# The recurrence of a state-space layer: states by eights per channel half, outputs in the idle half of PSUM, states broadcast singly, the first four during the preparation

## The chip, the cores and the metric

The kernel runs on one core of a Trainium2 chip. The metric is the device time of one execution in microseconds (us), lower being better. The kernel before takes 2307.43 us, the median of 3 runs (2304.76 to 2310.21).

## What is computed

The program is a small network of two layers on an input of 4 sequences of 1024 tokens with 128 channels. Each layer has an attention-like part and a feed-forward part, with adaptive layer norms around them. Only the attention-like part of layer 0 is touched here. It is a state-space layer with 256 inner channels and 16 states:

```python
xz = x @ in_proj_w + in_proj_b;  xc, z = split(xz)
xc = silu(causal_conv4(xc) + conv_b)
delta_s, B, u = split(xc @ x_proj_w + x_proj_b)       # 16, 16, 256 columns
delta = softplus(delta_s @ dt_proj_w + dt_proj_b)
A = -[1 .. 16]
# for each of 256 channels and 16 states, over the 1024 tokens:
h[t] = exp(delta[t] * A[n]) * h[t-1] + delta[t] * B[t, n] * u[t]
y = sum over n of h + u * D
out = (y * silu(z)) @ out_proj_w + out_proj_b
```

The value `delta * u` is called w in the kernel. B depends on the token and the state but not on the channel.

## The kernel before, in words

Channels lie on the 128 partitions and tokens along the free dimension, so the 256 inner channels are two channel halves c = 0 and 1, and each sequence b (0 to 3, called a batch here) is 1024 columns.

**The preparation** (`mamba_inputs`, L241) goes through 8 tiles of 512 tokens and writes u, delta, w and the gate zs to SBUF. TensorE projects the normalized input `h` (L282); the 16 rows of B for each tile go from SBUF to a DRAM scratch (`B_dram`, L429) on SyncE's queue, since they have to come back spread over all partitions. The tile of `h` is read for the last time by L282 of tile 7, two tiles ahead of the B rows of that tile. A barrier of all engines ends the preparation.

**The recurrence** (`mamba_scan`, L434) is 4 batches of 32 units. A unit is one state n and one channel half c, on 128 partitions x 1024 tokens, and each engine does one step of it, in the same order of units:

- SyncE loads B of four states at once, spread over all partitions, to one of the two halves of `Bb` (L493): 2048 KB per load, 16 loads. A half is loaded again when GpSimd has done the eight units that read it.
- ScalarE computes the decay exp(-(n+1) delta) to one of two PSUM buffers, `ring` (L502), once the scan that read this buffer is over.
- GpSimd multiplies w by B to one of three SBUF buffers, `inp` (L517), once the scan three units back is over.
- VectorE scans (L545) decay and input to one of two SBUF buffers, `st`. It waits for the decay, for the input, and for TensorE to have summed the state of two units back.
- TensorE adds the state to `p_y` in PSUM by two matmuls against the identity (L581). Ahead of the first state of each channel half it starts the sum with u times the diagonal of D (L577, two matmuls).

The units of a batch are ordered by fours: states 0 to 3 of half 0, the same of half 1, states 4 to 7 of half 0, and so on. So both halves of `p_y` are in use until the end of a batch: half 0 is complete with unit 27 and half 1 with unit 31. VectorE multiplies each by its gate (`gated`, L528): half 0 behind unit 30, half 1 behind unit 2 of the next batch. The first states of the next batch, at units 0 and 4, overwrite a half of `p_y`, and wait for its gating.

The output projection of a batch (`project`, L563, four matmuls) goes to a place in `ring`, in the stream of decays: it takes the turn between units 7 and 8 of the next batch. TensorE issues it as a block behind its sum of unit 6. VectorE adds it to x (`add_output`, L535) behind the scan of unit 7, and ScalarE may fill that place again only then. After the last batch the gating, the projection and the addition run one after the other over the full 1024 columns.

PSUM has no room beside these: `p_y` takes 4 banks and `ring` 4. TensorE waits for `out_w` (L569), loaded at the start of the recurrence, ahead of everything.

The memory of `h` is given back after the preparation (`ah_`) and used again by the buffers of the recurrence.

Of the kernel before, what the change touches and what calls it, by code (L numbers as in the profile page):

```python
# [17 lines left out]
ALU = mybir.AluOpType  # L18
# [6 lines left out]
P = 128  # L25
# [6 lines left out]
NS = 16  # L32
EPS = 1e-5
# [207 lines left out]
def mamba_inputs(nc, tag, W, h, u, delta, w, zs, B_dram, one_col):  # L241
# [4 lines left out]
    with PhaseMemory(nc, tag) as m:  # L246
# [28 lines left out]
        with nc.Block() as block:  # L275
# [158 lines left out]
def mamba_scan(nc, tag, W, x, u, delta, w, zs, B_dram, ident, mod):  # L434

    NG = 4
    CH = NS // NG
# [4 lines left out]
    PROJECT_AFTER = 7  # L442
    with PhaseMemory(nc, tag) as m:
        Bb = m.sb("Bb", [P, 2, NG, L])
# [7 lines left out]
        B_in = [m.sem(f"B_in{k}") for k in range(2)]  # L452
# [13 lines left out]
        def place(b, k):  # L466

            return U * b + k + b - (1 if k <= PROJECT_AFTER and b > 0 else 0)

        def place_out(b):  # L470

            return place(b + 1, PROJECT_AFTER) + 1 if b < NB - 1 else place(b, U - 1) + 1

        outs = {place_out(b): b for b in range(NB)}
        scans = {place(b, k): U * b + k for b in range(NB) for k in range(U)}

        def wait_ring(eng, at):

            if at - ND in outs:
                eng.wait_ge(add_done, outs[at - ND] + 1)  # L480
            elif at >= ND:
                eng.wait_ge(st_done, scans[at - ND] + 1)

        with nc.Block() as block:
            @block.sync
            def _(sp):
                sp.dma_start(out_w[:, :, :], W["out_w"]).then_inc(out_w_in, 16)
                for b in range(NB):
                    for q in range(CH):
                        n = CH * b + q  # L490
                        if n >= 2:
                            sp.wait_ge(inp_done, 8 * (n - 1))
                        sp.dma_start(Bb[:, q % 2, :, :], B_dram[q * NG:(q + 1) * NG, b * L:(b + 1) * L].partition_broadcast(P)  # L493
                                     ).then_inc(B_in[q % 2], 16)

            @block.scalar
            def _(act):
                nc.scalar.preload_act_table_set(LN_EXP)
                for b in range(NB):
                    for k, (q, c, n, i) in enumerate(units):  # L500
                        wait_ring(act, place(b, k))
                        nc.scalar.activation(ring[place(b, k) % ND][:, :], delta[:, c, b * L:(b + 1) * L], ACT.Exp,  # L502
# [7 lines left out]
            def _(pool):  # L510
                for b in range(NB):
                    for k, (q, c, n, i) in enumerate(units):
# [4 lines left out]
                        nc.gpsimd.tensor_tensor(inp[:, at % NI, :], w[:, c, b * L:(b + 1) * L], Bb[:, q % 2, i, :], ALU.mult).then_inc(inp_done, 1)  # L517

            @block.vector
            def _(dve):  # L520
# [4 lines left out]
                def gated(b, c):  # L525

                    dve.wait_ge(sum_done, U * b + 28 + 4 * c)
# [3 lines left out]
                def add_output(b):  # L531
# [3 lines left out]
                    nc.vector.scalar_tensor_tensor(out=xt, in0=ring[place_out(b) % ND][:, :], scalar=mod[:, 2, b:b + 1], in1=xt,  # L535
                                                   op0=ALU.mult, op1=ALU.add).then_inc(add_done, 1)

                for b in range(NB):
                    for k in range(U):
# [5 lines left out]
                        nc.vector.tensor_tensor_scan(st[:, at % NT, :], ring[place(b, k) % ND][:, :], inp[:, at % NI, :], 0.0,  # L545
                                                     ALU.mult, ALU.add).then_inc(st_done, 1)
                        if k == 2 and b > 0:
                            gated(b - 1, 1)
                        if k == PROJECT_AFTER and b > 0:
                            add_output(b - 1)  # L550
                        if k == 30:
                            gated(b, 0)
                gated(NB - 1, 1)
                add_output(NB - 1)

            @block.tensor
            def _(pe):
                def project(b):
                    pe.wait_ge(y_done, 2 * b + 2)
                    wait_ring(pe, place_out(b))  # L560
                    for a in range(2):
                        for c in range(2):
                            last = nc.tensor.matmul(ring[place_out(b) % ND][:, a * TILE:(a + 1) * TILE], out_w[:, c, :],  # L563
                                                    zs[:, c, b * L + a * TILE:b * L + (a + 1) * TILE],
                                                    start=c == 0, stop=c == 1)
                    last.then_inc(o_done, 1)

                pe.wait_ge(init_done, 2)
                pe.wait_ge(out_w_in, 16)  # L569
                for b in range(NB):  # L570
                    for k, (q, c, n, i) in enumerate(units):
# [12 lines left out]
                        if k == PROJECT_AFTER - 1 and b > 0:  # L584
                            project(b - 1)
# [1961 lines left out]
```

## Time and profile before

| what | us |
|---|---|
| median of the runs | 2307.43 |
| the profiled execution, its own time | 2310.93 |
| its span in the profile | 2309.2 |
| first input product of the recurrence (GpSimd) starts | 160.7 |
| last addition of the recurrence (VectorE) ends | 488.6 |
| VectorE busy between 162 and 482 us | 297.4 of 320 |
| GpSimd busy between 162 and 482 us | 294.8 of 320 |
| TensorE busy between 162 and 482 us | 273.2 of 320 |
| granted clock of TensorE, whole program | 0.942 |

The recurrence with its start is about a seventh of the span. The program's phases follow one another with barriers between them. The three busy times between 162 and 482 us are those of the recurrence alone.

### The profile page before, as it was taken

The numbers are of one execution on the slowest core, as the hardware profiler recorded it, in microseconds if no ns is written. First come the engines' busy times: TensorE is split into PE (matmuls) and PEld (weight loads), VectorE is DVE, ScalarE is ACT, GpSimd is POOL, SyncE is SP. The second block draws the span as 40 slices with busy tenths as digits, with TensorE's granted clock in tenths as the row PEclk, the third lists the DMA queues.
The fourth block names the chain that finished last, engine by engine and source line by source line (L and its number), as shares of the span: only waits on it lengthen the run. The fifth ranks groups of instructions, "written<-read, shape, count | busy, mean of one in ns | idle before, by whom it ended". The sixth has DMA issues, their size and how long they took to land. (4 is left out here: it accounts for less than half of the span.)

```text
span 2309.2 us, 41607 instructions
## 1 busy us (share of the span) xinstructions
PE 2001.2 (87%) x14076; PEld 1258.2 (54%) x14076; DVE 1693.7 (73%) x4335; ACT 1307.8 (57%) x2668; POOL 979.0 (42%) x879
## 2 busy tenths in 40 slices
PE   6958888876999999749999977989898799899886
PEld 3313333325777777337777735656565566556554
DVE  3639999965888888548888946686676866766766
ACT  4944344443666665314445445775777566857765
POOL 0349899823000000434445424454353544544534
PEclk9979999986999999869999998999999989999998
DMA  1023333212112110362220011101000011011000
GB/s 64 4 77 109 109 110 109 73 74 76 37 37 74 37 37 0 140 201 49 56 56 27 19 69 44 36 2 35 17 20 29 1 45 35 2 35 36 2 1 37
DMA packets 43761, 116.69 MB, mean 51 GB/s; under 512 B 4648, under 2 KB 13632, under 8 KB 41088
## 3 DMA queue, kind: packets, MB, share of 16 engines
q1 hardware_dynamic: 43552, 114.06, 16.3%
q8 instruction: 113, 1.85, 0.3%
q14 instruction: 96, 0.79, 0.1%
HBM read 82.71 MB, written 16.12 MB: 43 GB/s over the span
## 5 line engine op out<-in xcount | busy, mean ns | idle before, releaser
L517 POOL TENSOR_TENSOR ms_inp<-a_w,ms_Bb 128x1024 f32<-128x1024 f32 x128 | 296.0, 2344 | 30.4 <-DVE ms_st L545 19.6
L545 DVE TENSOR_TENSOR_SCAN ms_st<-ms_ring,ms_inp 128x1024 f32<-128x1024 f32 x128 | 286.6, 2279 | 21.1 <-POOL ms_inp L517 11.4
L581 PE MATMUL ms_p_y<-ms_st,k_consts 128*128 128x512 f32 x512 | 252.8, 619 | 52.3 <-DVE ms_st L545 52.3
L1732 ACT ACTIVATE at_sqq<-at_sqk,at_nb,at_rnq 128x128 f32<-128x128 f32 x512 | 247.6, 486 | 16.8 <-DVE at_nb L1839 14.9
L809 ACT ACTIVATE mo_hid<-mo_p_up,b_gw 128x512 f32<-128x512 f32 x256 | 170.0, 694 | 130.9 <-PE mo_p_up L93 130.4
L1798 DVE SCALAR_TENSOR_TENSOR at_oT<-at_bank,d_dv,d_tables 128x512 f32<-128x512 f32 x256 | 180.9, 747 | 82.4 <-ACT at_sqq L1692 43.3
L502 ACT ACTIVATE ms_ring<-a_delta 128x1024 f32<-128x1024 f32 x128 | 131.8, 1030 | 187.5 <-DVE ms_st L545 176.8
L1920 POOL TENSOR_TENSOR at_sqq<-at_sqq,at_rs 128x256 f32<-128x256 f32 x256 | 162.2, 648 | 154.1 <-DVE at_rs L1847 152.0
L1293 ACT ACTIVATE ba_pT<-ba_p_t 128x512 f32<-128x512 f32 x240 | 133.3, 597 | 163.5 <-PE ba_p_t L1177 161.6
L1144 POOL TENSOR_SCALAR_AFFINE_SELECT ba_pT<-ba_pT 128x512 f32<-128x512 f32 x224 | 138.4, 635 | 170.7 <-ACT ba_pT L1293 169.4
L581 PEld LDWEIGHTS ms_p_y<-ms_st,k_consts 128*128 128x128 f32 x512 | 89.0, 191 | 214.9 <-DVE ms_st L545 144.3
L86 DVE TENSOR_TENSOR mo_hid_lo<-mo_hid,mo_hid_hi 128x512 fp32r<-128x512 f32 x256 | 173.7, 691 | 14.7 <-ACT mo_hid_hi L813 9.6
L1915 POOL TENSOR_TENSOR at_q<-at_oT 128x512 f32<-128x512 f32 x64 | 101.8, 1590 | 188.6 <-DVE at_oT L1798 187.5
L1311 DVE CUSTOM_DVE_ANT_0 ba_dump<-ba_p_s,c_cm,ba_gmin 128x256 f32<-128x256 f32 x384 | 162.4, 479 | 23.4 <-PE ba_p_s L1159 22.4
L2313 POOL MEMSET c_kst<- 128x1024 f32 x8 | 7.3, 949 | 391.7 <-POOLq L2336 391.7
L1602 PE MATMUL at_bank<-k_consts,at_sqq 128*128 128x128 f32 x512 | 113.9, 319 | 39.3 <-POOL at_sqq L1920 35.4
L93 PE MATMUL at_bank<-at_sh_hi,d_qk_w_hi 128*128 128x512 f32 x256 | 125.0, 488 | 17.3 <-DVE at_oT L1798 17.3
L1159 PE MATMUL ba_p_s<-c_kst,c_qx 128*128 128x256 f32 (+1 forms) x512 | 120.3, 324 | 21.4 <-DVE ba_mask_r L81 15.9
L1830 DVE CUSTOM_DVE_ANT_0 at_sqk<-at_bank,d_masks 128x128 f32<-128x128 f32 x512 | 117.9, 287 | 13.4 <-PE at_bank L1584 12.0
L1159 PEld LDWEIGHTS ba_p_s<-c_kst,c_qx 128*128 128x128 f32 x512 | 87.1, 200 | 58.2 <-DVE ba_nmx L1311 23.2
L93 PE MATMUL mo_p_up<-mo_h_hi,b_w_hi 128*128 128x512 f32 x256 | 102.5, 400 | 5.5 <-DVE mo_h_lo L86 5.5
L1602 PEld LDWEIGHTS at_bank<-k_consts,at_sqq 128*128 128x128 f32 x512 | 56.9, 152 | 89.8 <-issue 45.3
(259 smaller groups left out, 5125.3 us busy)
## 6 DMA issues: line engine op xcount, KB each, us to landing
ms_Bb<-B_scratch SPq DMA_DIRECT2D x16, 2048.0 KB
mo_wb<-w_scratch SPq DMA_DIRECT2D x8, 2048.0 KB
at_v_mid<-at_v SPq DMA_DIRECT2D x24, 512.0 KB, 4.4
qk_scratch<-rq_hi SPq DMA_DIRECT2D x32, 256.0 KB, 4.5
c_kst<-qk_scratch SPq DMA_DIRECT2D x16, 416.0 KB
c_qx<-qk_scratch SPq DMA_DIRECT2D x64, 104.0 KB
bw_w_full<-in_W SPq DMA_DIRECT2D x2, 2048.0 KB
qk_scratch<-rq_lo SPq DMA_DIRECT2D x16, 256.0 KB, 4.7
```

What stands on the lines that cost most here:

```text
L86: return engine.tensor_tensor(lo.bitcast(F32R), full, hi, ALU.subtract)
L93: last = nc.tensor.matmul(out, w[i].bitcast(F32R), x[j].bitcast(F32R), start=start and n == 0, stop=stop and n == 2)
L517: nc.gpsimd.tensor_tensor(inp[:, at % NI, :], w[:, c, b * L:(b + 1) * L], Bb[:, q % 2, i, :], ALU.mult).then_inc(inp_done, 1)
L545: nc.vector.tensor_tensor_scan(st[:, at % NT, :], ring[place(b, k) % ND][:, :], inp[:, at % NI, :], 0.0, ALU.mult, ALU.add).then_inc(st_do ...
L581: last = nc.tensor.matmul(p_y[:, c, a, :], ident, st[:, at % NT, a * TILE:(a + 1) * TILE], start=False, stop=n == NS - 1)
L809: nc.scalar.activation(hid[:, i, :], p_up[:, i, :], ACT.Gelu_apprx_tanh, bias=bias).then_inc(gelu_done, 1)
L1159: last = nc.tensor.matmul(p_s[:, e, G % 2 * W2:G % 2 * W2 + k1 - k0], qx[:, slot, 4 * G + s, c0:c0 + QT].bitcast(F32R), kst[:, g // NI8 % ...
L1311: nc.vector.tensor_tensor_reduce(dump[:, u % 2, 0:width], p_s[:, G // 2, G % 2 * W2:G % 2 * W2 + width], mask_s[:, 1 if g % NI8 == 1 else ...
L1602: return nc.tensor.transpose(to[:, c * QT:(c + 1) * QT], block, ident)
L1732: nc.scalar.activation(pr[:, H % RP, c, :], ms[:, H % 2, c, :], ACT.Exp, bias=nb[:, H % 2, c:c + 1], scale=rnq[:, i, 4 * hf + c:4 * hf + c ...
L1798: last = nc.vector.scalar_tensor_tensor(out=turned[:, u % 2, a, :], in0=bank[2 * a + u % 2][:, :], scalar=W["scales"][:, 2 * z + a:2 * z + ...
L1920: nc.gpsimd.tensor_tensor(part, part, rs[:, H % 2, 2 * p:2 * p + 2].unsqueeze(2).to_broadcast([P, 2, QT]), ALU.mult).then_inc(pn_done, 1)
```

## The change

The functions `mamba_inputs` and `mamba_scan` change. The DMAs that spread B carry one state (512 KB) instead of four, to one of 8 slots; four slots lie in the memory of `h`, which is kept for this, and four in a new buffer. States 0 to 3 of batch 0 are loaded by SyncE during the preparation, two after its write of tile 5 and two after that of tile 6. The units of a batch are ordered by eights: states 0 to 7 of half 0, the same of half 1, states 8 to 15 of half 0, the same of half 1. Half 1 of `p_y` is thereby free for the first eight units of a batch, and the projection goes there instead of `ring`, one matmul behind each of the sums of units 3 to 6. The gating of half 1 moves from behind unit 2 to behind unit 1 of the next batch, that of half 0 from behind unit 30 to behind unit 25. The wait of TensorE for `out_w` moves to the first projection. The end of the last batch runs in two halves of 512 columns.

```diff
+AHEAD = 4
@@ mamba_inputs, SyncE
                         sp.dma_start(B_dram[:, cols(2 * p + j)], dsB[16:32, j, :]).then_inc(B_out[j], 16)
+                        t = 2 * p + j
+                        if t in (5, 6):
+                            n0 = 2 * (t - 5)
+                            sp.wait_ge(in_done, 16 * (t - 4))
+                            for z in range(2):
+                                sp.wait_ge(B_out[z], 32)
+                            for n in (n0, n0 + 1):
+                                sp.dma_start(h[:, n * L:(n + 1) * L], state_rows(B_dram, n, 0)).then_inc(B_in[n], 16)
+def state_rows(B_dram, n, b):
+    return B_dram[n:n + 1, b * L:(b + 1) * L].partition_broadcast(P)
@@ mamba_scan
-        Bb = m.sb("Bb", [P, 2, NG, L])
+        B_rest = m.sb("B_rest", [P, SLOTS - AHEAD, L])
-        units = [(q, c, q * NG + i, i) for q in range(CH) for c in range(2) for i in range(NG)]
+        units = [(SLOTS * e + i, c) for e in range(NS // SLOTS) for c in range(2) for i in range(SLOTS)]
+        def last_use(i):
+            b, n = divmod(i, NS)
+            return U * b + units.index((n, 1))
+        def row(n):
+            s = n % SLOTS
+            return B_first[:, s * L:(s + 1) * L] if s < AHEAD else B_rest[:, s - AHEAD, :]
@@ SyncE
-                sp.dma_start(out_w[:, :, :], W["out_w"]).then_inc(out_w_in, 16)
-                        if n >= 2:
-                            sp.wait_ge(inp_done, 8 * (n - 1))
-                        sp.dma_start(Bb[:, q % 2, :, :], B_dram[q * NG:(q + 1) * NG, b * L:(b + 1) * L].partition_broadcast(P)
-                                     ).then_inc(B_in[q % 2], 16)
+                for i in range(AHEAD, NB * NS):
+                    b, n = divmod(i, NS)
+                    if i >= SLOTS:
+                        sp.wait_ge(inp_done, last_use(i - SLOTS) + 1)
+                    sp.dma_start(row(n), state_rows(B_dram, n, b)).then_inc(B_in[n % SLOTS], 16)
+                    if i == SLOTS - 1:
+                        sp.dma_start(out_w[:, :, :], W["out_w"]).then_inc(out_w_in, 16)
@@ ScalarE
-                        wait_ring(act, place(b, k))
+                        if at >= ND:
+                            act.wait_ge(st_done, at - ND + 1)
@@ GpSimd
-                        pool.wait_ge(B_in[q % 2], 32 * b + 16 * (q // 2) + 16)
+                        pool.wait_ge(B_in[n % SLOTS], 16 * ((NS * b + n) // SLOTS + 1))
@@ VectorE
-                    nc.vector.scalar_tensor_tensor(out=xt, in0=ring[place_out(b) % ND][:, :], scalar=mod[:, 2, b:b + 1], in1=xt,
-                                                   op0=ALU.mult, op1=ALU.add).then_inc(add_done, 1)
+                    nc.vector.scalar_tensor_tensor(out=xt, in0=p_y[:, 1, :, :].rearrange("q a n -> q (a n)"),
+                                                   scalar=mod[:, 2, b:b + 1], in1=xt, op0=ALU.mult, op1=ALU.add
+                                                   ).then_inc(add_done, 1)
-                        if k == 2 and b > 0:
+                        if k == 1 and b > 0:
                             gated(b - 1, 1)
-                        if k == PROJECT_AFTER and b > 0:
+                        if k == 7 and b > 0:
                             add_output(b - 1)
-                        if k == 30:
+                        if k == 25:
                             gated(b, 0)
-                gated(NB - 1, 1)
-                add_output(NB - 1)
+                dve.wait_ge(sum_done, U * NB)
+                for a in range(2):
+                    nc.vector.tensor_tensor(zs[:, 1, at], p_y[:, 1, a, :], zs[:, 1, at], ALU.mult).then_inc(tail_y, 1)
+                for a in range(2):
+                    dve.wait_ge(tail_o, a + 1)
+                    nc.vector.scalar_tensor_tensor(out=x[:, at], in0=p_y[:, 1, a, :], ...).then_inc(add_done, 1)
@@ TensorE
-                pe.wait_ge(out_w_in, 16)
                         if n == 0:
                             if b > 0:
-                                pe.wait_ge(y_done, 2 * b + c - 1)
+                                if c == 0:
+                                    pe.wait_ge(y_done, 2 * b - 1)
+                                else:
+                                    pe.wait_ge(add_done, b)
-                        if k == PROJECT_AFTER - 1 and b > 0:
-                            project(b - 1)
-                project(NB - 1)
+                        if b > 0 and 3 <= k < 7:
+                            if k == 3:
+                                pe.wait_ge(out_w_in, 16)
+                                pe.wait_ge(y_done, 2 * b)
+                            mm = project(b - 1, (k - 3) // 2, (k - 3) % 2)
+                            if k == 6:
+                                mm.then_inc(o_done, 1)
+                pe.wait_ge(y_done, 2 * NB - 1)
+                for a in range(2):
+                    pe.wait_ge(tail_y, a + 1)
+                    project(NB - 1, a, 0)
+                    project(NB - 1, a, 1).then_inc(tail_o, 1)
```

## Rows read from the trace of the kernel before

**Rows 1.** The page, part 1: busy time and share of each engine.

```profile
PE 2001.2 (87%) x14076; PEld 1258.2 (54%) x14076; DVE 1693.7 (73%) x4335; ACT 1307.8 (57%) x2668; POOL 979.0 (42%) x879
```

**Rows 2.** Groups by line, 150 to 490 us: busy, mean ns | idle before, releasers.

```profile
L517 POOL TENSOR_TENSOR ms_inp<-a_w,ms_Bb 128x1024 f32<-128x1024 f32 x128 | 296.0, 2344 | 30.4 <-DVE ms_st L545 19.6 <-DMA ms_Bb<-B_scratch 10.7
L545 DVE TENSOR_TENSOR_SCAN ms_st<-ms_ring,ms_inp 128x1024 f32<-128x1024 f32 x128 | 286.6, 2279 | 21.1 <-POOL ms_inp L517 11.4 <-ACT ms_ring L502 8.0 <-PE ms_p_y L581 1.7
```

**Rows 3.** Waits, 150 to 490 us: who waited for whom, total us, times, longest.

```profile
DVE k_x L535 <- PE ms_ring L563: 13.8, 4, 3.8
...
POOL ms_inp L517 <- DMA ms_Bb<-B_scratch: 10.7, 1, 10.7
DVE ms_st L545 <- ACT ms_ring L502: 8.0, 7, 1.1
...
DVE ms_st L545 <- PE ms_p_y L581: 1.7, 1, 1.7
```

**Rows 4.** Timeline of VectorE: start, duration, line, count, [idle before, releaser].

```profile
163.16 4.59 DVE L545 TENSOR_TENSOR_SCAN ms_st<-ms_ring,ms_inp 128x1024 f32<-128x1024 f32 x2 [11.43 <-POOL ms_inp L517]
...
235.28 1.20 DVE L528 TENSOR_TENSOR a_zs<-ms_p_y,a_zs 128x1024 f32<-128x1024 f32 x1
236.40 6.75 DVE L545 TENSOR_TENSOR_SCAN ms_st<-ms_ring,ms_inp 128x1024 f32<-128x1024 f32 x3
244.28 2.29 DVE L545 TENSOR_TENSOR_SCAN ms_st<-ms_ring,ms_inp 128x1024 f32<-128x1024 f32 x1 [1.14 <-ACT ms_ring L502]
...
263.29 1.28 DVE L535 SCALAR_TENSOR_TENSOR k_x<-ms_ring,k_mod,k_x 128x1024 f32<-128x1024 f32 x1 [3.33 <-PE ms_ring L563]
264.49 51.38 DVE L545 TENSOR_TENSOR_SCAN ms_st<-ms_ring,ms_inp 128x1024 f32<-128x1024 f32 x23
315.79 1.20 DVE L528 TENSOR_TENSOR a_zs<-ms_p_y,a_zs 128x1024 f32<-128x1024 f32 x1
...
477.94 2.28 DVE L545 TENSOR_TENSOR_SCAN ms_st<-ms_ring,ms_inp 128x1024 f32<-128x1024 f32 x1
482.29 1.22 DVE L528 TENSOR_TENSOR a_zs<-ms_p_y,a_zs 128x1024 f32<-128x1024 f32 x1 [2.08 <-PE ms_p_y L581]
487.31 1.28 DVE L535 SCALAR_TENSOR_TENSOR k_x<-ms_ring,k_mod,k_x 128x1024 f32<-128x1024 f32 x1 [3.79 <-PE ms_ring L563]
```

**Rows 5.** Timeline of GpSimd.

```profile
160.72 20.77 POOL L517 TENSOR_TENSOR ms_inp<-a_w,ms_Bb 128x1024 f32<-128x1024 f32 x9 [10.68 <-DMA ms_Bb<-B_scratch]
181.94 67.14 POOL L517 TENSOR_TENSOR ms_inp<-a_w,ms_Bb 128x1024 f32<-128x1024 f32 x29 [0.45 <-DVE ms_st L545]
```

**Rows 6.** Timeline of all engines around the start of the recurrence.

```profile
134.18 0.30 SPq L429 DMA_DIRECT2D B_scratch<-mi_dsB  x1
...
150.84 1.28 ACT L498 ACT_TABLE_LOAD   x1 [5.64 <-PEq L50]
...
151.24 0.98 SPq L493 DMA_DIRECT2D ms_Bb<-B_scratch  x2
...
153.09 3.39 PE L577 MATMUL ms_p_y<-a_u,ms_diag_D 128*128 128x512 f32 x4 [13.10 <-DMA ms_out_w<-in_out_w]
```

**Rows 7.** Timeline of all engines around the first change of batch.

```profile
238.73 1.98 PE L581 MATMUL ms_p_y<-ms_st,k_consts 128*128 128x512 f32 x4 [1.33 <-DVE ms_st L545]
...
240.55 1.88 PE L577 MATMUL ms_p_y<-a_u,ms_diag_D 128*128 128x512 f32 x4
...
259.66 3.60 PE L563 MATMUL ms_ring<-a_zs,ms_out_w 128*128 128x512 f32 x8
```

**Rows 8.** Windows of 1 us: busy by engine, granted clock, DMA share, GB/s.

```profile
156.00:157.00 1.00, 0.48 (x1) 0.00 (x0) 0.00 (x0) 0.00 (x0) 0.00 (x0) 1.00 1.00 311
```

**Rows 9.** Timeline around tiles 5 and 6 of the preparation.

```profile
112.37 10.98 SPq L429 DMA_DIRECT2D B_scratch<-mi_dsB  x2
```

**Rows 10.** DMA issues: engine, count, KB each, median us from issue to landing.

```profile
at_v_mid<-at_v SPq DMA_DIRECT2D x24, 512.0 KB, 4.4
```

**Rows 11.** One line (L216) of the next layer norm: ns min/median/max, first and last start.

```profile
L216 DVE TENSOR_TENSOR ln_xn<-ln_cen,ln_rstd x8: 691/692/692, 500.2 to 513.4; 128x512 f32<-128x512 f32 x8
```

More of the change, by code:

```diff
@@ L462, in mamba_scan @@
         add_done = m.sem("add_done")
-        units = [(q, c, q * NG + i, i) for q in range(CH) for c in range(2) for i in range(NG)]
[L466 to L482, printed above, removed]
+        tail_y = m.sem("tail_y")
+        tail_o = m.sem("tail_o")
+        units = [(SLOTS * e + i, c) for e in range(NS // SLOTS) for c in range(2) for i in range(SLOTS)]
[5 more added lines that the diff above has]
+            return B_first[:, s * L:(s + 1) * L] if s < AHEAD else B_rest[:, s - AHEAD, :]
         with nc.Block() as block:
@@ L499, in _ @@
                 for b in range(NB):
-                    for k, (q, c, n, i) in enumerate(units):
-                        wait_ring(act, place(b, k))
-                        nc.scalar.activation(ring[place(b, k) % ND][:, :], delta[:, c, b * L:(b + 1) * L], ACT.Exp,
+                    for k, (n, c) in enumerate(units):
+                        at = U * b + k
+                        if at >= ND:
+                            act.wait_ge(st_done, at - ND + 1)
+                        nc.scalar.activation(ring[at % ND][:, :], delta[:, c, b * L:(b + 1) * L], ACT.Exp,
                                              scale=-float(n + 1)).then_inc(dec_done, 1)
@@ L525, in gated @@
                 def gated(b, c):
-                    dve.wait_ge(sum_done, U * b + 28 + 4 * c)
+                    dve.wait_ge(sum_done, U * b + units.index((NS - 1, c)) + 1)
                     nc.vector.tensor_tensor(zs[:, c, b * L:(b + 1) * L], p_y[:, c, :, :].rearrange("q a n -> q (a n)"),
@@ L556, in _, with project @@
+                dve.wait_ge(xb_done, NB)
+                for a in range(2):
+                    at = slice(last * L + a * TILE, last * L + (a + 1) * TILE)
+                    dve.wait_ge(tail_o, a + 1)
+                    nc.vector.scalar_tensor_tensor(out=x[:, at], in0=p_y[:, 1, a, :], scalar=mod[:, 2, last:last + 1], in1=x[:, at],
+                                                   op0=ALU.mult, op1=ALU.add).then_inc(add_done, 1)
             @block.tensor
             def _(pe):
[L558 to L566, printed above, removed]
+                def project(b, a, c):
+                    at = b * L + a * TILE
+                    return nc.tensor.matmul(p_y[:, 1, a, :], out_w[:, c, :], zs[:, c, at:at + TILE], start=c == 0, stop=c == 1)
@@ L568, in _ @@
                 pe.wait_ge(init_done, 2)
-                pe.wait_ge(out_w_in, 16)
                 for b in range(NB):
-                    for k, (q, c, n, i) in enumerate(units):
+                    for k, (n, c) in enumerate(units):
                         at = U * b + k
@@ L2256, in build @@
             B_dram = nc.dram_tensor("B_scratch", [NS, T], F32, kind="Internal").ap()
-            with PhaseMemory(nc, "ah_") as ah:
-                h = ah.sb("h", [P, T])
-                wait_for(nc, x_loaded, 48)
-                layernorm(nc, "ln1_", x, h, center, mean, eps_col[:, :], mod0[:, 1, :], mod0[:, 0, :])
-                wait_for(nc, w_loaded, 48)
-                mamba_inputs(nc, "mi_", W, h, u, delta, w, zs, B_dram, one_col[:, :])
-            mamba_scan(nc, "ms_", W, x, u, delta, w, zs, B_dram, ident, mod0)
+            h = a.sb("h", [P, T])
+            B_in = [a.sem(f"B_in{n}") for n in range(8)]
+            wait_for(nc, x_loaded, 48)
+            layernorm(nc, "ln1_", x, h, center, mean, eps_col[:, :], mod0[:, 1, :], mod0[:, 0, :])
+            wait_for(nc, w_loaded, 48)
+            mamba_inputs(nc, "mi_", W, h, u, delta, w, zs, B_dram, B_in, one_col[:, :])
+            mamba_scan(nc, "ms_", W, x, u, delta, w, zs, B_dram, h, B_in, ident, mod0)
         with PhaseMemory(nc, "b_") as b:
```

20 lines of the change are left out of this document (8 added, 12 removed).

## The prediction, made before the changed kernel was run

> **What bounds the kernel now.** I read the page first: TensorE is busy 87% of the span [rows 1], but that is a mean over phases with different limits. The phase that changes has to be read by itself. The groups by line for 150 to 490 us [rows 2] show two engines nearly full: GpSimd with 128 products of 2344 ns and VectorE with 128 scans of 2279 ns. In the timeline instructions overlap a little at their ends, so the pace is what counts. VectorE: 23 scans from 264.49 to 315.79, 2.23 us each [rows 4]. GpSimd: 29 products in 67.14 us, so 28 steps in 64.80, 2.31 each [rows 5]. VectorE also gates (pace 236.40 - 235.28 = 1.12) and adds (264.49 - 263.29 = 1.20). A batch without any stall would be 32 x 2.23 + 2 x 1.12 + 1.20 = 74.8 us on VectorE and 32 x 2.31 = 74.0 on GpSimd. The batches do repeat every 315.79 - 235.28 = 80.5 us [rows 4]. So 5.7 us of each are stalls of VectorE, and the waits name them [rows 3]: 4 waits of the addition for the projection (13.8 us, 3.33 each but the last) and 7 short waits of the scan (8.0 us, 1.14 each). GpSimd's own idle time is mostly that its three buffers are full, so VectorE with its waits sets the end.
>
> The short waits are put down to ScalarE, but the order shows TensorE behind them. At 238.73 TensorE starts the sum of the last unit, at 240.55 the diagonal of the next half, then the first sum of it [rows 7]. A record of a matmul takes (3.60 - 0.59) / 7 = 0.43 us, 0.59 being what the last record shows, and a sum has 4 records. So 238.73 + 12 x 0.43 + 0.29 for the signal = 244.2, and the scan that needs this sum starts at 244.28 [rows 4]. VectorE has two scans (4.46 us) to cover 5.5 us. This happens at each of the 8 starts of a half but the very first: 7 times.
>
> **The start.** GpSimd begins at 160.72, when the first 2048 KB load has landed [rows 5]; the other engines begin the phase at 150.84 [rows 6]. In the changed kernel the first four states have been loaded in the preparation, and nothing else holds the first product: I put it at 150.9. Gain 9.8 us. What is late next? The decay: table load at 150.84 for 1.28 us, first decay some 1.03 us later, at 153.2; the first product ends at 150.9 + 2.34 = 153.2, and a scan follows 0.1 us behind it (163.16 against 160.72 + 2.34 [rows 4, 5]). No loss. Rows 4 to 7: the old load of 2048 KB landed 9.4 us after its issue (151.24 to 160.7 [rows 5, 6]), so even if four states of 512 KB arrived only together they would be there at 160.7, where the fifth product would start at 150.9 + 4 x 2.31 = 160.1: 0.6 us lost at most, 0 if they land one by one, which I take. The loads in the preparation cost their issues on SyncE's queue (two loads 0.98 us in all [rows 6]), behind the writes of tiles 5 and 6, which lie 11 us apart, as do those of 6 and 7 (112.37, 123.0, 134.18 [rows 6, 9]). Two loads are 1024 KB, half of 9.4 us: over before the next write. What they wait for is long past. So the preparation stays as it is; at worst tile 7's write comes 2 us late and ends the preparation 2 us later, for a gain of 7.8.
>
> TensorE's diagonal needs no `out_w` now and starts at about 151.7 instead of 153.09. Its four records took 3.39 us, 0.85 each, the lower level of the clock (1.2 GHz); from 156 on the granted clock is 1.00 (2.4 GHz) [rows 6, 8]. Before, TensorE then idled until 165.5, fell back, and the third scan waited 1.7 us for the slow first sum [rows 3]. Now the first sum comes at 155.7, right behind the diagonal, and I take that wait as gone. If all of it stays it costs 0.7 us (the rest is covered by GpSimd's slower pace in batch 0).
>
> **Batch 0.** Times from GpSimd's first start S. Input k is ready at S + 2.31 (k+1) + 0.1. GpSimd is slower than VectorE, so scans 0 to 9 run at its pace. Unit 8 now begins half 1: sum 7, diagonal, sum 8 are 12 records behind the end of scan 7 (started at S + 18.6, ended 20.9), so scan 10 starts at 20.9 + 0.1 + 5.2 + 0.3 = 26.4 to 26.5, not at 25.5. That lead is used up at unit 25, whose input is ready at 60.3. From there VectorE does a scan, the gating and six scans: 2.2 + 1.1 + 13.4 gives 77.0 for the start of batch 1. Before it was 236.40 + 2.23 - 160.72 = 77.9 [rows 4, 5]. Gain 0.9 us.
>
> **Batches 1 to 3.** The two short stalls are each covered now. Behind unit 31's end: two scans and the gating, moved ahead of unit 2, are 4.46 + 1.12 = 5.6 us against the 5.5 of the twelve records. Behind unit 7 the addition (1.20) stands where the second diagonal falls, 4.46 + 1.20 = 5.7 against 5.5 to 5.6. Gain 2 x 1.14, and at worst both covers miss by 0.2. The projection: its four matmuls (8 records) now stand singly behind sums 3 to 6. From the end of scan 3 TensorE has 4 x 4 + 8 = 24 records, 10.3 us, and the signal: the addition may start 10.3 + 0.1 + 0.3 = 10.7 us later. VectorE has four scans there, 8.9 us. So the stall is 1.8 instead of 3.3 (a block of 12 records against one scan before [rows 4, 7]). A scan also needs the sum of two units back, and ahead of scans 6 and 7 that comes a few tenths late; these stalls lie inside the 1.8, since the addition waits for TensorE's 24 records either way. Bounds: 0, if TensorE had this slack elsewhere, and 3.3 as now. The `ring` no longer loses a turn, which gave no stall of VectorE anyway. A batch is then 74.8 + 1.8 = 76.6 us, 3.9 less than 80.5; three of them 11.7 us. GpSimd's 74.0 stays below.
>
> **Loads of one state.** Same bytes; 60 DMAs instead of 16. A slot is free when its half-1 unit is done and is needed 8 units later, 18 to 19 us. Eight states may be issued in 18.6 us and the last is needed 16 units after the first was issued, 35 us: 4.3 us per state is still hidden. The 2048 KB load gives 2.4 us per state at most; the nearest row with 512 KB lands in 4.4 us each, and such transfers overlap [rows 10]. I take 2.4: nothing.
>
> By the Trainium skill, "DMA: Bandwidth & Descriptors", Anatomy of one DMA, each DMA pays about 2 us fixed beside its bytes; by that rule one state would land in 3.2 us, an estimate of that page, and splitting loads is the wrong direction. It speaks of one DMA alone, and whether it adds up over a queue is the fourth rival's question.
>
> **The end.** Before: last scan ends 480.2, addition ends 488.6, 8.4 us. Now: sum 2.1 (482.29 - 480.2), half a gating 0.69 [rows 11], 8 records 3.4, signals 0.35, half an addition 0.69: 7.2. Gain 1.1 us; between 0 and 2.
>
> **Sum**: 9.8 + 0.9 + 11.7 + 1.1 = 23.5 us. The profiled execution took 2310.9 (span 2309.2), which would become 2287.4; against the median of the runs, 2307.4, it is 2283.9. Later phases are the same code behind a barrier.
>
> **Rivals.** (1) The projection does not fit between the sums: TensorE falls behind and the short stalls return. For it: the covers are only 0.1 us wide. Against it: TensorE idles up to 1.3 us ahead of a sum [rows 7]. The batches then stay at 80.5 and only start, batch 0 and end gain: 2307.4 - 11.8 = 2295.6. (2) The early loads delay the preparation, or states 4 to 7 come late: half of the start is lost, 4.9 us, 2288.8. The gaps of 11 us between the writes speak against it. (3) VectorE has no stall at the projection (the 1.8 vanish, and GpSimd is nearly the bound): 3 x 1.8 more, 2278.5. The count of records speaks against it. (4) Slower: the loads of single states become the bound. 128 reads of the same 4 KB, and 60 completions on one queue. Up to 4.3 us per state they are hidden; above 4.8 they set the pace (8 states per 16 units, 38.3 us), and at about 5.5 the 60 loads (330 us) use up the whole gain. At 6 us they would take 360 us, 53 more than the 306.8 to the last scan: 2283.9 + 53 = 2337. For it only the 4.4 of rows 10, if these did not overlap; against it the 2.4 from the large loads, which read rows just as often.
>
> **Chances.** Forecast 0.70, rival (1) 0.10, (2) 0.06, (3) 0.06, (4) 0.04, no change at all by something outside this phase 0.04. Faster by over 0.2% (4.6 us, about what a measurement can tell) 0.92, within 0.2% 0.04, slower 0.04. The forecast's own range is 2280 to 2288, from the bounds above and 0.1% of the runs; to (3) and into (2) and (1) it becomes 2277 to 2293.
>
> **What would show it.** GpSimd's first product near 150.9 with no wait for a DMA; the third scan without a wait; one short stall ahead of scan 10 of batch 0 and none later; a wait of the addition of some 1.5 to 1.8 us three times; batches 76.6 us apart; the last addition ending about 7.2 us behind the last scan. Wrong would be: waits of GpSimd for B (rival 4), batches of 80 (rival 1), a barrier later than 150.8 (rival 2).

## The result, and the profile after

The changed kernel takes 2283.39 us (median of 4 runs, 2281.13 to 2287.19) against 2306.10 for the kernel before beside it: a ratio of 0.9897, interval 0.9880 to 0.9913. It is 22.7 us faster; 23.5 were forecast, and 2283.9 as the time. Repeated later beside the kernel before it was 2283.89 against 2304.25 us, ratio 0.9907 (0.9892 to 0.9921).

The phase of the recurrence, though, is shorter by less. I measure it from its first instruction on ScalarE (the table load) to the first load of the next phase on SyncE: 150.84 to 489.75 = 338.9 us before, 149.40 to 468.44 = 319.0 after. The two lines of that next load, before and after:

```profile
489.75 0.35 SPq L2280 DMA_DIRECT2D b_gw<-in_gate  x1
468.44 0.33 SPq L2301 DMA_DIRECT2D b_gw<-in_gate  x1
```

That is 19.9 us. So one step of the sum was wrong by several microseconds, and the agreement of the totals hides it. The timeline of the changed kernel, all engines, around the start (start us, duration, engine, line, operation, count, [idle before, releaser]), shows where:

```profile
149.40 1.28 ACT L502 ACT_TABLE_LOAD   x1 [5.64 <-PEq L51]
149.41 1.75 SPq L496 DMA_DIRECT2D ms_B_rest<-B_scratch  x4
149.42 6.94 POOL L523 TENSOR_TENSOR ms_inp<-a_w,a_h 128x1024 f32<-128x1024 f32 x3 [0.83 <-POOLq L51]
149.44 4.70 DVE L528 TENSOR_SCALAR ms_diag_D<-k_consts,k_vecs 128x128 f32<-128x128 f32 x2 [12.01 <-PEq L51]
150.70 1.97 ACT L508 ACTIVATE ms_ring<-a_delta 128x1024 f32<-128x1024 f32 x2
...
154.07 2.32 DVE L529 TENSOR_SCALAR ms_gate_b<-k_mod,k_vecs 128x4 f32<-128x4 f32 x1
...
154.20 3.55 PE L589 MATMUL ms_p_y<-a_u,ms_diag_D 128*128 128x512 f32 x4 [15.65 <-DVE ms_diag_D L528]
...
156.30 22.31 DVE L552 TENSOR_TENSOR_SCAN ms_st<-ms_ring,ms_inp 128x1024 f32<-128x1024 f32 x10
```

GpSimd starts at once, as forecast, and so does the table load. But VectorE's three small instructions, which prepare the diagonal and the gated bias, take 4.70 us (two) and 2.32 us (one). They are the same three that took 0.71 and 0.22 us in the kernel before, while GpSimd waited for its load:

```profile
150.88 0.71 DVE L522 TENSOR_SCALAR ms_diag_D<-k_consts,k_vecs 128x128 f32<-128x128 f32 x2 [12.02 <-PEq L50]
151.51 0.22 DVE L523 TENSOR_SCALAR ms_gate_b<-k_mod,k_vecs 128x4 f32<-128x4 f32 x1
```

The first scan starts 6.9 us into the phase instead of the 2.45 of the forecast; before it was 12.3 [rows 4, 6]. By then GpSimd has filled all three input buffers.

VectorE's timeline of the changed kernel over the end of batch 0 and into batch 1, and at the end of the phase:

```profile
179.76 35.72 DVE L552 TENSOR_TENSOR_SCAN ms_st<-ms_ring,ms_inp 128x1024 f32<-128x1024 f32 x16 [1.14 <-ACT ms_ring L508]
215.39 1.20 DVE L534 TENSOR_TENSOR a_zs<-ms_p_y,a_zs 128x1024 f32<-128x1024 f32 x1
216.51 17.85 DVE L552 TENSOR_TENSOR_SCAN ms_st<-ms_ring,ms_inp 128x1024 f32<-128x1024 f32 x8
234.28 1.20 DVE L534 TENSOR_TENSOR a_zs<-ms_p_y,a_zs 128x1024 f32<-128x1024 f32 x1
235.51 8.94 DVE L552 TENSOR_TENSOR_SCAN ms_st<-ms_ring,ms_inp 128x1024 f32<-128x1024 f32 x4
244.73 2.29 DVE L552 TENSOR_TENSOR_SCAN ms_st<-ms_ring,ms_inp 128x1024 f32<-128x1024 f32 x1 [0.28 <-PE ms_p_y L593]
247.30 2.29 DVE L552 TENSOR_TENSOR_SCAN ms_st<-ms_ring,ms_inp 128x1024 f32<-128x1024 f32 x1 [0.28 <-POOL ms_inp L523]
250.64 1.28 DVE L541 SCALAR_TENSOR_TENSOR k_x<-ms_p_y,k_mod,k_x 128x1024 f32<-128x1024 f32 x1 [1.05 <-PE ms_p_y L576]
251.84 40.17 DVE L552 TENSOR_TENSOR_SCAN ms_st<-ms_ring,ms_inp 128x1024 f32<-128x1024 f32 x18
291.93 1.20 DVE L534 TENSOR_TENSOR a_zs<-ms_p_y,a_zs 128x1024 f32<-128x1024 f32 x1
...
446.48 13.39 DVE L552 TENSOR_TENSOR_SCAN ms_st<-ms_ring,ms_inp 128x1024 f32<-128x1024 f32 x6
461.94 1.29 DVE L564 TENSOR_TENSOR a_zs<-ms_p_y,a_zs 128x512 f32<-128x512 f32 x2 [2.08 <-PE ms_p_y L593]
464.84 0.75 DVE L569 SCALAR_TENSOR_TENSOR k_x<-ms_p_y,k_mod,k_x 128x512 f32<-128x512 f32 x1 [1.61 <-PE ms_p_y L576]
466.49 0.75 DVE L569 SCALAR_TENSOR_TENSOR k_x<-ms_p_y,k_mod,k_x 128x512 f32<-128x512 f32 x1 [0.90 <-PE ms_p_y L576]
```

Gating to gating a batch now takes 291.93 - 215.39 = 76.5 us, where it was 80.5 [rows 4]. One short stall of 1.14 is left, ahead of scan 10 of batch 0. The addition waits 1.05 us instead of 3.33, with two stalls of 0.28 ahead of it. The waits of the whole phase (who waited for whom: us in total, times, longest) show no wait for a DMA at all; GpSimd waits for VectorE's scans alone:

```profile
POOL ms_inp L523 <- DVE ms_st L552: 10.9, 11, 2.4
...
DVE k_x L541 <- PE ms_p_y L576: 3.1, 3, 1.0
...
DVE ms_st L552 <- ACT ms_ring L508: 1.1, 1, 1.1
...
DVE ms_st L552 <- POOL ms_inp L523: 0.9, 3, 0.3
DVE ms_st L552 <- PE ms_p_y L593: 0.9, 3, 0.3
```

By stage, in us, each counted inside the phase:

| stage | before | after | gain | forecast |
|---|---|---|---|---|
| phase start to first scan | 12.3 | 6.9 | 5.4 | 9.8 |
| first scan to that of batch 1 | 75.5 | 73.6 | 1.9 | 0.9 |
| batches 1 to 3 | 241.6 | 230.0 | 11.6 | 11.7 |
| last scan to last addition | 8.4 | 7.4 | 1.0 | 1.1 |
| phase | 338.9 | 319.0 | 19.9 | 23.5 |

The first scan of batch 1 starts at 238.6 before (236.40 + 2.23) and at 229.9 after (216.51 + six scans); from the last addition to the next phase's first load it is 1.2 us in both. The spans differ by 23.8 us. The other 3.9 lie outside the phase: it begins 1.4 us earlier, and what follows is 2.5 us shorter.

### The profile page after: what moved, and what is told of

Read it like the earlier page. It is cut to its first block and busy times, and to the rows that moved or that the text cites. A ratio compares the mean times of both kernels' runs of the same rounds, so it can differ in the third digit from the quotient of the medians.

```text
span 2285.4 us, 41658 instructions
## 1 busy us (share of the span) xinstructions
PE 1999.0 (87%) x14076; PEld 1258.4 (55%) x14076; DVE 1700.1 (74%) x4337; ACT 1304.6 (57%) x2668; POOL 978.6 (43%) x879
## 5 line engine op out<-in xcount | busy, mean ns | idle before, releaser
L523 POOL TENSOR_TENSOR ms_inp<-a_w,a_h 128x1024 f32<-128x1024 f32 x64 | 148.7, 2351 | 10.3 <-DVE ms_st L552 9.5
L523 POOL TENSOR_TENSOR ms_inp<-a_w,ms_B_rest 128x1024 f32<-128x1024 f32 x64 | 148.5, 2350 | 1.4 <-DVE ms_st L552 1.4
L1180 PEld LDWEIGHTS ba_p_s<-c_kst,c_qx 128*128 128x128 f32 x512 | 86.8, 199 | 57.2 <-DVE ba_nmx L1332 22.7
```

The source lines that it names most:

```text
L1180: last = nc.tensor.matmul(p_s[:, e, G % 2 * W2:G % 2 * W2 + k1 - k0], qx[:, slot, 4 * G + s, c0:c0 + QT].bitcast(F32R), kst[:, g // NI8 % ...
```

## The experiments

The theory after the first look: VectorE's small instructions wait for the running product of GpSimd since both work on SBUF, and everything else went as forecast. The rival: a start of a phase, or loads that land, make them slow. All variants below are edits of the changed kernel; "phase" is measured as above.

**The small products in the preparation.** They are taken out of the recurrence and go to VectorE's idle end of `mamba_inputs`, and write into the memory of the projection weights, which are no longer read by then.

```diff
@@ mamba_inputs, VectorE
                 steps(nc.vector, step)
+                dve.wait_ge(in_done, 4 * NT)
+                for c in range(2):
+                    nc.vector.tensor_scalar(diag_D[:, c, :], ident, W["D"][:, c:c + 1], None, ALU.mult)
+                nc.vector.tensor_scalar(gate_b[:, :], mod[:, 2, :], W["out_b"], None, ALU.mult)
```

> The two products for the diagonal and the one for the gated bias (three VectorE tensor_scalar instructions) move from the start of the recurrence to VectorE's idle end of the preparation. Theory: at the start they wait for the running product of GpSimd, and that holds the first scan back by 4.4 us. Then the first scan starts 2.4 us after the phase begins instead of 6.9, batch 0 runs at GpSimd's pace again, and of the 4.4 us some 3.5 remain: median near 2279.9. Rival: they were long because it was the start of a phase or because loads were landing, and what follows is late for the same reason: they are as long elsewhere or the scan starts as late, no gain.

Phase 315.4 us, 3.6 less (3.5 expected); first scan 2.5 us into it. The timeline of VectorE in this kernel, end of the preparation and start of the recurrence:

```profile
137.27 0.66 DVE L415 TENSOR_SCALAR a_in_w<-k_consts,k_vecs 128x128 f32<-128x128 f32 x2
137.86 0.22 DVE L416 TENSOR_SCALAR a_in_w<-k_mod,k_vecs 128x4 f32<-128x4 f32 x1
...
152.09 23.05 DVE L548 TENSOR_TENSOR_SCAN ms_st<-ms_ring,ms_inp 128x1024 f32<-128x1024 f32 x10 [14.02 <-POOL ms_inp L523]
176.12 35.97 DVE L548 TENSOR_TENSOR_SCAN ms_st<-ms_ring,ms_inp 128x1024 f32<-128x1024 f32 x16 [0.98 <-PE ms_p_y L588]
```

Ten scans now take 23.05 us where they took 22.31: GpSimd's pace of 2.31 us, as the forecast had it for batch 0. So 4.4 us earlier at the first scan gives back 0.8 until batch 1. The median was 2282.44 us (5 runs), only 1.0 below the 2283.39 measured at another time and 2.5 above the 2279.9 expected; the phase is the sharper measure, and the gain in it is not shown by the medians.

**GpSimd waits for them.** One line, `pool.wait_ge(init_done, 3)`, ahead of GpSimd's loop.

> GpSimd waits for VectorE's three small instructions ahead of its first product; nothing else changes, and the loads of states 4 to 7 land as before. Theory (they share access to SBUF with GpSimd's products): they take 0.29, 0.29 and 0.22 us, the first product starts 1.0 us into the phase, the first scan 3.4 us, phase about 2.5 us shorter. Rival (start of a phase, or loads landing): they still take 7 us, the first product starts then, and the phase is 2 to 4 us longer.

VectorE's timeline of this kernel:

```profile
149.57 0.71 DVE L529 TENSOR_SCALAR ms_diag_D<-k_consts,k_vecs 128x128 f32<-128x128 f32 x2 [12.00 <-PEq L51]
150.19 0.22 DVE L530 TENSOR_SCALAR ms_gate_b<-k_mod,k_vecs 128x4 f32<-128x4 f32 x1
152.95 23.03 DVE L553 TENSOR_TENSOR_SCAN ms_st<-ms_ring,ms_inp 128x1024 f32<-128x1024 f32 x10 [2.53 <-POOL ms_inp L524]
```

The same instructions at the same place, with the same loads landing (issued at 149.53), take 0.71 and 0.22 us once GpSimd stands still. Phase 316.4, 2.7 less (2.5 expected): a wait that was added makes the kernel faster. That rules out the start of the phase. It rules out the loads for the first of the three: in both kernels they move no bytes before 150.2 us, and the first instruction takes 0.35 us here (0.71 for two) and about 2.4 in the changed kernel. For the other two the ends speak: in the changed kernel GpSimd's second and third product start at 151.72 and 154.02 and the third ends at 156.36, and VectorE's three instructions end at 151.8, 154.1 and 156.4.

**A probe amid the recurrence.** Instructions of 128x4 elements on VectorE, in batches 1 to 3, outputs unused.

```diff
+                        if b > 0 and k == 12:
+                            nc.vector.tensor_scalar(probe[:, 0, b, :], mod[:, 2, :], W["out_b"], None, ALU.mult)
+                        if b > 0 and k == 15:
+                            nc.vector.tensor_scalar(probe[:, 1, b, :], ring[at % ND][:, 0:NB], W["out_b"], None, ALU.mult)
+                        if b > 0 and k == 18:
+                            nc.vector.tensor_tensor(probe[:, 2, b, :], mod[:, 2, :], mod[:, 1, :], ALU.mult)
+                        if b > 0 and k == 21:
+                            nc.vector.tensor_copy(probe[:, 3, b, :], mod[:, 2, :])
```

> Four extra VectorE instructions of 128x4 elements per batch, in batches 1 to 3, amid GpSimd's products: ahead of scan 12 a tensor_scalar from SBUF to SBUF, ahead of scan 15 the same with its input in PSUM, ahead of scan 18 a tensor_tensor with both inputs in SBUF, ahead of scan 21 a copy from SBUF to SBUF. Their outputs are not used. Theory (an instruction of VectorE that takes both SBUF ports waits for GpSimd's running product): tensor_scalar and copy from SBUF last up to 2.3 us, the one from PSUM 0.2; the tensor_tensor with two SBUF inputs waits too if what counts is a second read port. Rival (the start of a phase made them long): all four take 0.2 us here.

The lines of this kernel's probe buffer (ns min/median/max, first and last start):

```profile
L554 DVE TENSOR_SCALAR ms_probe<-k_mod,k_vecs x3: 490/491/491, 261.7 to 417.4; 128x4 f32<-128x4 f32 x3
L556 DVE TENSOR_SCALAR ms_probe<-ms_ring,k_vecs x3: 199/199/201, 268.8 to 424.5; 128x4 f32<-128x4 f32 x3
L558 DVE TENSOR_TENSOR ms_probe<-k_mod x3: 585/585/589, 275.5 to 431.2; 128x4 f32<-128x4 f32 x3
L560 DVE COPY ms_probe<-k_mod x3: 441/441/444, 282.7 to 438.4; 128x4 f32<-128x4 f32 x3
```

and GpSimd's products at that time, from the timeline:

```profile
257.52 9.36 POOL L524 TENSOR_TENSOR ms_inp<-a_w,ms_B_rest 128x1024 f32<-128x1024 f32 x4
266.83 9.28 POOL L524 TENSOR_TENSOR ms_inp<-a_w,a_h 128x1024 f32<-128x1024 f32 x4
276.07 9.35 POOL L524 TENSOR_TENSOR ms_inp<-a_w,ms_B_rest 128x1024 f32<-128x1024 f32 x4
```

The three with their inputs in SBUF take 0.44 to 0.59 us, the one with its input in PSUM 0.20. None takes the "up to 2.3", and the ends tell why. In batch 1 the tensor_scalar ends at 261.71 + 0.49 = 262.20, and the third product of the first group starts at 257.52 + 2 x 2.31 = 262.1. The tensor_tensor ends at 276.13 (product at 276.07), the copy at 283.15 (product at 283.1). Each ends within 0.1 us of a product's end: they wait for the rest of the running one, which the rhythm of the recurrence made short. The one from PSUM ends at 268.97, before the next product starts at 269.1, and did not wait. Three samples of each, all alike, so only one phase of the rhythm was seen. With the twelve probes, 5.2 us of VectorE, the phase took 322.6 us, 3.5 more than the changed kernel's.

**Late loads.** The first four states are loaded at the start of the recurrence: the lines added to `mamba_inputs` go, and `range(AHEAD, NB * NS)` becomes `range(NB * NS)`.

> The first four states are loaded at the start of the recurrence, one per DMA, instead of in the preparation. Theory: what gave the start its gain is mostly the size of the first load, and a load of 512 KB lands within 3 to 4 us. The three small VectorE instructions then run while GpSimd waits for it and take 0.3 us each; the first product starts 3 to 4 us into the phase, the first scan 5.5 to 6.5 us, as against 6.9 now; phase and time unchanged within 1 us. Rival: the loading ahead is worth the whole difference to the kernel before: the first product starts 9 us into the phase and the time is 5 to 6 us longer.

Phase 321.5, 2.4 more than with the early loads: outside the "within 1 us" of the theory, and less than half of the rival's 5 to 6. GpSimd's and VectorE's lines of this kernel:

```profile
149.93 0.70 DVE L520 TENSOR_SCALAR ms_diag_D<-k_consts,k_vecs 128x128 f32<-128x128 f32 x2 [12.01 <-PEq L51]
...
154.48 9.25 POOL L515 TENSOR_TENSOR ms_inp<-a_w,a_h 128x1024 f32<-128x1024 f32 x4 [5.39 <-DMA a_h<-B_scratch]
...
156.93 4.59 DVE L544 TENSOR_TENSOR_SCAN ms_st<-ms_ring,ms_inp 128x1024 f32<-128x1024 f32 x2 [6.15 <-POOL ms_inp L515]
163.19 2.29 DVE L544 TENSOR_TENSOR_SCAN ms_st<-ms_ring,ms_inp 128x1024 f32<-128x1024 f32 x1 [1.68 <-PE ms_p_y L585]
```

The first load of 512 KB, issued at 149.89 with seven more behind it, frees the first product at 154.48: 4.6 us, not 3 to 4. The first scan comes 7.0 us into the phase, level with the 6.9 of the changed kernel, as the three small instructions now fall in GpSimd's wait. What costs the 2.4 is mostly that the wait of 1.68 us for TensorE's slow first sum is back, with one of 0.35 behind it. The median was 2285.0 us against 2282.44 of the first experiment beside it; their phases differ by more, 6.1 us, and this case's medians do not resolve such differences well (see below). So of the 5.4 us gained up to the first scan 5.3 are there without any loading ahead (12.3 to 7.0 us); what is left for them is mainly the smaller first load, though here `out_w` is also loaded behind the states and not ahead of them, which this run does not separate. The loading ahead brought 2.4 us over the phase, since the small instructions ate the rest.

**The projection as a block** behind unit 6, into the same idle half.

```diff
-                        if b > 0 and 3 <= k < 7:
+                        if b > 0 and k == 6:
...
+                            for i in range(4):
+                                mm = project(b - 1, i // 2, i % 2)
```

> The four matmuls of the projection stand as a block behind the sum of unit 6, as before the change, but still write to the idle half of PSUM. Theory by records of TensorE: the addition waits 3.3 us instead of 1.05 and the two stalls of 0.28 ahead of units 6 and 7 go, so a batch takes 78.2 instead of 76.5 us and the phase 5.1 us more. Rival: the place of the outputs was what counted, not the spreading: batches stay at 76.5.

Phase 323.9, 4.8 more (5.1 expected), batches of 78.2: what counted was the spreading, not the place of the outputs. VectorE's line of the addition in this kernel has the old wait:

```profile
252.18 1.28 DVE L541 SCALAR_TENSOR_TENSOR k_x<-ms_p_y,k_mod,k_x 128x1024 f32<-128x1024 f32 x1 [3.33 <-PE ms_p_y L576]
```

**The gating of half 1 behind unit 2** again, not unit 1 (`k == 1` becomes `k == 2`).

> In the changed kernel the gating of half 1 goes back behind unit 2 of the next batch. Theory (two scans and the gating cover the twelve records of TensorE at the change of batch): without the cover the scan of unit 2 waits 1.14 us again, three times: batches of 77.6, phase 3.4 us longer. Rival: the later wait for the projection shrinks by as much and the batch stays at 76.5.

Phase 322.5, 3.5 more, batches of 77.7; the timeline of VectorE has the stall, the others as they were:

```profile
235.46 2.29 DVE L552 TENSOR_TENSOR_SCAN ms_st<-ms_ring,ms_inp 128x1024 f32<-128x1024 f32 x1 [1.14 <-ACT ms_ring L508]
237.67 1.20 DVE L534 TENSOR_TENSOR a_zs<-ms_p_y,a_zs 128x1024 f32<-128x1024 f32 x1
238.79 6.75 DVE L552 TENSOR_TENSOR_SCAN ms_st<-ms_ring,ms_inp 128x1024 f32<-128x1024 f32 x3
```

It names ScalarE, as in the kernel before; in batch 3 the same stall of 1.14 is put down to GpSimd. The rows of ScalarE and TensorE ahead of it show who it was:

```profile
232.17 1.03 ACT L508 ACTIVATE ms_ring<-a_delta 128x1024 f32<-128x1024 f32 x1 [1.26 <-DVE ms_st L552]
233.45 3.60 PE L593 MATMUL ms_p_y<-ms_st,k_consts 128*128 128x512 f32 x8
```

The scan at 235.46 is that of unit 2. Its decay was done at 232.17 + 1.03 = 233.20. It also needs TensorE's sum of unit 0, the first four of these eight records: 233.45 + 4 x 0.43 + 0.29 = 235.46. So TensorE's chain of diagonal and sums is what it waits for.

**The projection one unit earlier** (`3 <= k < 7` becomes `2 <= k < 6`).

> The four matmuls of the projection stand behind the sums of units 2 to 5 instead of 3 to 6. Theory (the addition waits only for TensorE's 24 records): counted from the end of scan 2, the outputs are ready 10.7 us later and five scans take 11.2, so the addition waits no more; the scans of units 5, 6 and 7 wait 0.2, 0.35 and 0.35 us for late sums. 0.9 instead of 1.6 us per batch: batches of 75.8, phase 2.1 us shorter. Rival: the waits only move from the addition to the scans, 76.5 as now.

Phase 316.9, 2.1 less, as expected; batches of 75.85 us. The addition waits no more, and the waits ahead of units 5, 6 and 7 are 0.28 each:

```profile
242.56 2.29 DVE L552 TENSOR_TENSOR_SCAN ms_st<-ms_ring,ms_inp 128x1024 f32<-128x1024 f32 x1 [0.28 <-PE ms_p_y L593]
...
249.92 1.26 DVE L541 SCALAR_TENSOR_TENSOR k_x<-ms_p_y,k_mod,k_x 128x1024 f32<-128x1024 f32 x1
```

**Three edits together.** The first experiment, the projection one unit earlier, and a shorter end: the half of the last projection that needs only channel half 0 is done during the last batch, in half 0 of `p_y`.

```diff
+                        if b == NB - 1 and k in (27, 29):
+                            pe.wait_ge(y_done, 2 * NB - 1)
+                            project(b, (k - 27) // 2, 0, 0)
...
-                    project(NB - 1, a, 0)
-                    project(NB - 1, a, 1).then_inc(tail_o, 1)
+                    project(NB - 1, a, 1, 0).then_inc(tail_o, 1)
```

> Three edits together: the small VectorE products in the preparation, the projection behind sums 2 to 5, and for the last batch the half of the projection that needs channel half 0 alone goes to the other half of p_y behind the sums of units 27 and 29, so that two matmuls remain at the end. Theory: 3.6 + 2.1 + 1.9 us less than the changed kernel, phase 311.4 us, median 2275.8. Rival: GpSimd, with 74.0 us per batch, takes over as the bound as VectorE's waits go, and only the start's 3.6 us and some of the end's remain: 2279.

Phase 311.9 against 311.4 expected; batches 75.9, so GpSimd does not take over. Median 2278.99 us (5 runs, 2274.24 to 2282.15), 3 us above the expectation; against the kernel before 0.9883 (0.9864 to 0.9902). So it was run again, beside the changed kernel:

> The version with three further edits, beside the changed kernel. Its phase was 7.2 us shorter, its median only 4.4 us lower, from different calls. Theory: beside each other the medians differ by 7.2, within 2. Rival: something outside the phase gives some of it back, and the difference stays near 4.

2279.00 us (5 runs, 2275.45 to 2280.16) against 2283.89 for the changed kernel: 4.9 us less, where 7.2 within 2 was expected: a miss. It is the fastest version found: its slowest run, 2280.16, is below the fastest of the changed kernel beside it, 2283.04. Part of the shortfall is in the second profile: its phase is 312.8 us, and it has again a wait for a slow first sum, which its first profile had not. VectorE's start in the second:

```profile
153.42 4.59 DVE L548 TENSOR_TENSOR_SCAN ms_st<-ms_ring,ms_inp 128x1024 f32<-128x1024 f32 x2 [14.20 <-POOL ms_inp L523]
159.58 17.87 DVE L548 TENSOR_TENSOR_SCAN ms_st<-ms_ring,ms_inp 128x1024 f32<-128x1024 f32 x8 [1.56 <-PE ms_p_y L588]
```

The other 1 to 2 us are not accounted for; they are within what the rest of the program varies by (next).

**What lies outside the phase.** The kernel before and the changed one were profiled once more.

> The kernel before, profiled a second time. Theory: the recurrence takes 338.9 us from its first table load to the next phase's first load, within 0.3 us, and starts somewhere between 149.4 and 150.9, since the 1.4 us by which the changed kernel started earlier are no work of the change. Rival: it starts at 150.8 again.

> The changed kernel once more, timed beside the kernel before and beside the version with three further edits. Theory: the phase takes 319.0 us as in the first profile, 19.9 less than before; the medians differ from before by 20 to 23, and what goes beyond 19.9 is the scatter of the runs, not the change. Rival: the change also shortens what lies outside the phase by some 3 us; then the difference of the medians is 23 again and not below 22.

The phases repeat to 0.1 us: 339.0 and 319.1. The rest does not. From the first load of the next phase to the end of the span, code that is the same in all, thirteen profiles of ten kernels gave 1811.7 to 1819.4 us; the kernel before 1819.4 and 1818.3, the changed one 1817.0 and 1818.4. The phase began at 149.4 and 149.9 in the changed kernel and at 150.8 and 151.5 in the kernel before, so the 151.5 lies outside what the theory of the first of these two expectations allowed. The eleven profiles of the changed kernel and its variants spread over 149.3 to 151.0. Most of the difference is there already when VectorE starts in the first layer norm, which the change does not touch: 25.7 and 26.1 us before, 24.7 and 25.0 after. There TensorE's weight loads follow one another every 0.85 us at first and every 0.43 later, though the profile gives a granted clock of 1.00 for that stretch in each. The faster pace begins at 21.1 and 21.8 us in the changed kernel and at 22.9 and 23.8 in the kernel before, but at 22.6 in the kernel with the probe and at 22.8 in the second profile of the three edits, whose phases began late too, at 150.3 and 151.0. So a late start is not bound to the kernel before. The difference of the medians was 20.4 us this time, and 22.7 the first: 19.9 and scatter, as far as these runs tell. The variants without a median ran once each: 2281.00 us (GpSimd waits), 2291.08 (block), 2287.62 (gating late), 2283.87 (projection earlier), 2289.22 (probe). The 2.1 us that the earlier projection takes off the phase do not show in its one time. Two profiles of each are few, and the kernel before was the later one both times, so whether some of the earlier start or of the shorter rest belongs to the change stays open.

## Why the prediction came out, and the step that failed

- **What bounds the kernel**: right. VectorE with its waits sets the pace; TensorE stands behind the short waits that the profile gives to ScalarE. Taking the gating out from between the scans, where it covered TensorE's chain, brings a wait of 1.14 us back per batch.
- **The start**: the step that failed. "Gain 9.8 us", "What is late next? The decay": next was VectorE, which had three small instructions to do ahead of its first scan. The sum has no term for them; it holds only if they stay at the 0.71 and 0.22 us of the kernel before. They were so short only because GpSimd stood still there, and the change moves GpSimd's start onto them. They took 7.0 us together, and the first scan came 4.4 us late. In the Trainium skill, "SBUF — State Buffer", SBUF: two separate sides, it is stated that VectorE and GpSimd share a pair of ports by an exclusive lock, and that an instruction of VectorE in a two-port mode, or with two SBUF inputs against a GpSimd instruction that reads SBUF, is blocked entirely while GpSimd holds it. The traces agree in the waits: each of the three ends with a product of GpSimd, and with GpSimd held back they take 0.71 and 0.22 us. In which mode the three ran no row shows. With three products of 2.31 us ahead of the first scan, the forecast would have been 2283.9 + 4.4 = 2288.3. The scans read one operand from PSUM and keep their pace of 2.23 beside GpSimd.
- **TensorE's diagonal early, the slow first sum gone**: the diagonal did not start at 151.7 but at 154.2, behind the late products. The wait was gone in the changed kernel, for a first scan that came later too. Where the first scan did come early, the wait was gone in three profiles (the first experiment, GpSimd waiting, and the three edits once) and 1.56 us in one (the three edits again), so it is not a certain gain.
- **Batch 0**: gain 1.9 instead of 0.9. The three full buffers gave VectorE a lead, so that it was not bound by GpSimd's pace. This is the delay of the start partly paid back: 4.4 lost, 1.0 returned against the forecast, 0.8 against the first experiment.
- **Batches 1 to 3**: 11.6 against 11.7. The stall of the projection was 0.28 + 0.28 + 1.05 = 1.6, forecast 1.8; both covers of 0.1 us held. In batch 1 there is one stall more, 0.35 ahead of unit 28, which the profile puts to issue; all variants have it, and its cause is open.
- **Loads of one state**: hidden, as forecast. The 4.6 us to the landing of the first of eight loads lie above the 2.4 I took and near the 4.4 that I had from the nearest row; it did not matter, as no product waits for a load. The 3.2 us worked out from the Trainium skill, "DMA: Bandwidth & Descriptors", Anatomy of one DMA, are an estimate for one DMA, by a fit to DMAs that GpSimd issues. Here SyncE issues several at once, and the measured 4.6 decides.
- **The end**: 1.0 against 1.1.
- **The total**: 22.7 measured, 23.5 forecast. The phase gave 19.9, so the sum was 3.6 us too large for it; the rest came from outside, where runs scatter by some microseconds. By the phase alone the time would have been 2306.1 - 19.9 = 2286.2 us, still inside the forecast's 2280 to 2288; that the median lay within 0.5 us of the 2283.9 was luck.

None of the rivals had this mechanism; the second had a loss of about this size at the start, 4.9 us, but by late loads. The first would have shown in batches of 80 us, the second in a late barrier or a wait for a load, the third in a batch without stalls, the fourth in waits for B: none of it is there.

## What to carry to other kernels

When a wait is taken away, look at what other engines did in its shadow: a duration read while the neighbour stood still is not the one it has beside it. A small VectorE instruction with its operands in SBUF can cost as much as the GpSimd instruction it meets, so put such ones where GpSimd is idle, or let GpSimd wait the microsecond. And count an in-order engine's records from the last release to the next one: the stalls at TensorE came out to 0.2 us that way, and pointed to the next edit.

## What the runs showed of the hardware that I had not expected

- A VectorE instruction of 128x4 elements took 2.32 us beside products of GpSimd of 2.34 us, and 0.22 us without. With its input in PSUM it took 0.20 beside them.
- A wait added on GpSimd made the phase 2.7 us shorter.
- The version with three edits had its first sum of the recurrence at the upper level of TensorE's clock in one profile (granted clock 1.00 from 154 us on, 2.0 us for four records) and at the lower in the other (granted clock 0.50 until 159 us, a wait of 1.56 us). TensorE had idled for 11.2 us and done the diagonal in 3.75 us ahead of it both times.
- Later phases with the same code varied by up to 7.7 us between profiles, while the recurrence repeated to 0.1 us in the kernel before and in the changed one.
